# Four weight transfers issued from ScalarE's queue instead of SyncE's in a recommender kernel

### What is the reference?

```python
user = user_emb[user_id]                                  # [2048, 64] from 125000 rows
hr   = hour_emb[hour]
face = scale[:, None, :] * tanh(stack([gender_emb[gender], attr_emb[attribute], age_emb[age]]))
emb  = concat([user, hr, face])                           # 5 x 64 per row
fm   = linear_part + 0.5 * (square(emb.sum(1)) - square(emb).sum(1)).sum(1)
vis  = visual @ visu_w.T + visu_b                         # [2048, 256] x [256, 64]
x    = relu(concat([emb.reshape(B, 320), vis]) @ w1.T + b1)   # 384 -> 512
x    = relu(x @ w2.T + b2)                                # 512 -> 512
x    = x @ w3.T + b3                                      # 512 -> 2
return softmax(fm + x, axis=1)
```

### What was edited?

The transfers of `fold_w`, `hidden1_w` and both halves of `w2` leave SyncE's program and stand at the head of ScalarE's, ahead of its first wait. Sizes, destinations and semaphores stay as they are; the order of the others on SyncE too.

```diff
             sp.dma_start(early[:], small_early).then_inc(early_in, 16)
-            sp.dma_start(fold_w_sb[:], fold_w).then_inc(fold_in, 16)
             sp.dma_start(b1_sb[:], b1_row).then_inc(b1_in, 16)
             sp.dma_start(late[:], small_late).then_inc(late_in, 16)
             sp.dma_start(tab[:, 0:2 * EMB + 2], lookup_tables).then_inc(tab_in, 16)
             rows(0, GROUP, first_in, vis_first_in)
-            sp.dma_start(w1_raw[:], hidden1_w).then_inc(w1_in, 16)
             rows(GROUP, 2 * GROUP, second_in, vis_second_in)
-            for k in range(2):
-                sp.dma_start(w2_raw[:, 2 * k:2 * k + 2, :], w2[:, 2 * k:2 * k + 2, :]).then_inc(w2_in[k], 16)
             sp.dma_start(scale_c[:], scale_cols).then_inc(scale_c_in, 16)
...
+            act.dma_start(fold_w_sb[:], fold_w).then_inc(fold_in, 16)
+            act.dma_start(w1_raw[:], hidden1_w).then_inc(w1_in, 16)
+            for k in range(2):
+                act.dma_start(w2_raw[:, 2 * k:2 * k + 2, :], w2[:, 2 * k:2 * k + 2, :]).then_inc(w2_in[k], 16)
 
             act.wait_ge(early_in, 16)
             nc.scalar.activation(fold_t[EMB:P, 0, :], fold_t[EMB:P, 0, :], ACT.Tanh)
```

### What did one profiled run look like?

How to read it: one execution, slowest core, us unless ns; L and a number is a source line. 1 busy time by engine, 2 the same in 40 slices (tenths; PEclk the granted TensorE clock), 3 DMA queues, 4 the chain that set the end, 5 groups by cost and what they waited for, 6 DMA issues and landing times. The chain is left out here.

```text
span 97.8 us, 1690 instructions
## 1 busy us (share of the span) xinstructions
PE 87.0 (89%) x496; PEld 71.5 (73%) x496; DVE 75.1 (77%) x195; ACT 44.7 (46%) x145; POOL 40.0 (41%) x42
## 2 busy tenths in 40 slices
PE   5999280999999999999999999999999998999900
PEld 1342070877988897889789988988798976989900
DVE  1400954898898699769896989697879999989972
ACT  5203926692682654456265617460855182620000
POOL 2473670777474077777777840000005901100000
PEclk9999999579999999999999999999999999999996
DMA  1989999986389839400000000000000000000000
GB/s 13 320 176 253 241 310 313 241 205 118 35 229 206 46 80 277 97 1 1 1 1 1 1 1 0 0 0 0 0 0 0 0 0 7 0 0 0 0 0 7
DMA packets 5240, 7.78 MB, mean 80 GB/s; under 512 B 1467, under 2 KB 2815, under 8 KB 5236
## 3 DMA queue, kind: packets, MB, share of 16 engines
q1 hardware_dynamic: 4212, 7.19, 23.7%
q0 software_dynamic: 1024, 0.54, 10.6%
HBM read 7.71 MB, written 0.02 MB: 79 GB/s over the span
## 5 line engine op out<-in xcount | busy, mean ns | idle before, releaser
L300 POOL DMA_INDIRECT user_rows<-user_emb,emb_idx x16 | 17.6, 1102 | 13.6 <-DMA user_rows<-user_emb,emb_idx 8.2
L705 PE MATMUL ps_l<-w_hi,h_lo 128*128 128x512 f32 x56 | 22.1, 395 | 0.0
L703 PE MATMUL ps_l<-w_hi,h_hi 128*128 128x512 f32 x56 | 22.1, 395 | 0.0
L704 PE MATMUL ps_l<-w_lo,h_hi 128*128 128x512 f32 x56 | 22.1, 395 | 0.0
L532 DVE SCALAR_TENSOR_TENSOR dot_sink<-hidden,out_b 128x512 f32<-128x512 f32 x28 | 18.3, 691 | 1.8 <-DVE hidden L528 0.2
L306 POOL DMA_INDIRECT fm_rows<-fm_user,fm_idx x16 | 15.8, 986 | 4.9 <-issue 4.9
L528 DVE TENSOR_TENSOR hidden<-ps_l,out_b 128x512 f32<-128x512 f32 x14 | 9.7, 690 | 6.2 <-PE ps_l L705 6.1
L705 PEld LDWEIGHTS ps_l<-w_hi,h_lo 128*128 128x128 f32 x56 | 10.5, 188 | 2.5
L403 ACT ACTIVATE h_hi<-ps_h 128x512 fp32r<-128x512 f32 x16 | 9.5, 599 | 5.8 <-PE ps_h L669 5.8
L704 PEld LDWEIGHTS ps_l<-w_lo,h_hi 128*128 128x128 f32 x56 | 10.5, 188 | 1.9
L703 PEld LDWEIGHTS ps_l<-w_hi,h_hi 128*128 128x128 f32 x56 | 10.5, 188 | 1.9
(11 more groups left out here) (98 smaller groups left out, 177.2 us busy)
## 6 DMA issues: line engine op xcount, KB each, us to landing
vis_in<-visual SPq DMA_DIRECT2D x3, 512.0 KB, 8.0
lookup_in<-lookup_inputs SPq DMA_DIRECT2D x3, 504.0 KB
w_raw<-w SPq DMA_DIRECT2D x2, 512.0 KB, 10.3
out_b<-out_rows SPq DMA_DIRECT2D x1, 768.0 KB, 11.4
fold_w_sb<-fold_w SPq DMA_DIRECT2D x1, 512.0 KB, 3.5
vis_in<-visual SPq DMA_DIRECT2D x2, 256.0 KB, 7.0
lookup_in<-lookup_inputs SPq DMA_DIRECT2D x2, 252.0 KB
user_rows<-user_emb,emb_idx POOLq DMA_INDIRECT x16, 5.7
```

The lines of the kernel that those rows point to most:

```text
L300: nc.gpsimd.indirect_dma_start(out=user_rows[:, t, :], out_offset=None, in_=user_emb, in_offset=bass.IndirectOffsetOnAxis(ap=emb_idx[:, t: ...
L703: nc.tensor.matmul(o, hi, r(w2_hi[:, k, :]), start=(k == 0), stop=False)
L704: nc.tensor.matmul(o, hi, r(w2_lo[:, k, :]), start=False, stop=False)
L705: last = nc.tensor.matmul(o, lo, r(w2_hi[:, k, :]), start=False, stop=(k == KT - 1))
```

### How long did it take before?

| what | before |
|---|---|
| median of 3 runs, us (lowest to highest) | 100.42 (99.72 to 100.6) |
| span of the profiled execution, us | 97.8 |
| mean granted clock of TensorE | 0.973 |
| PE busy | 87.0 us, 89% |
| VectorE busy | 75.1 us, 77% |
| ScalarE busy | 44.7 us, 46% |
| GpSimd busy | 40.0 us, 41% |
| moved | 7.78 MB |
| ScalarE's table load | at 0.74 us, 1.28 us long |

### What happened to the run time?

Slower: a run takes 2.2% more time than it did.

The changed kernel took 102.19 us (median of 4 runs, 101.78 to 102.93), the kernel before in the same rounds 100.5 us (99.72 to 100.6): 1.022 of the time before, 95% interval 1.0147 to 1.0292. Repeated later beside other kernels, the change took 1.031 (1.023 to 1.039). It is slower by 2 to 3%.

What follows compares the result with a forecast made beforehand. The prediction took the arrival of inputs to bound the kernel where the change acts. Gains of 1.0 + 0.8 = 1.8 us, less about 0.3, gave 1.5 us: 100.4 - 1.5 = 98.9 us, 8 times in 10 between 97.2 and 101.6.

Steps and rivals of the forecast that it cites:

- what bounds the kernel there: At start-up the kernel waits for inputs; whatever moves the first second-layer product, at 21.57 us, moves the end as much.
- the issues are hidden on ScalarE: At ScalarE's head, issues cost at most 3.86 us; most is hidden in 4.89 us idle before the first lookup block.
- the wait for w2: ScalarE's 0.83 us wait for w2's second half, until 18.77 us, mostly goes: 0.8 us gained.
- a visual block issued earlier: On SyncE the second visual block is issued about 1.0 us earlier, counted as 1.0 us gained.
- the later fold product and shared bandwidth: Fold product perhaps a microsecond later and two queues sharing the engines: together about 0.3 us lost.
- the strongest way to the other side: w2 ahead of first lookup and visual blocks: 4 us, ScalarE's slack takes 2.58, 1.4 remain: 101.8 us; over 1% slower 0.24.

### Why was the prediction wrong?

The prediction was 98.9 us in a range of 97.2 to 101.6, faster by over 1% with a chance of 0.50. Measured were 102.19 us, 1.022 of the time before: the wrong way, and outside the range.

**The main cause.** w2 came ahead of what is used first. Its two halves, 1 MB that ScalarE used only from 16.79 us on in the kernel before, were issued by 2.60 us, ahead of the first block of lookup inputs (252 KB) at 2.79 us, and took the DMA engines' time from the blocks that start the whole chain. The first lookup block was used at 12.96 us instead of 8.84. Three runs show it. With w2 alone put back at its old place in SyncE's queue, and the other two transfers left on ScalarE, the kernel took 0.9968 (0.9907 to 1.003) of the time before. With everything on SyncE, but w1 and w2 ahead of the first lookup block, it took 1.0541 (1.0407 to 1.0675). With all four on ScalarE, w2 issued behind the first lookup block and SyncE's later transfers held back until half of w2 had landed, it took 0.9952 (0.9906 to 0.9998). So neither the queue nor ScalarE's issues cost the time; the order does. Two more runs bound this. With w2 alone moved to the head of ScalarE's program the kernel took 1.0167 (1.0089 to 1.0245), so the fold weights and w1 may have a part in the loss. With w2 behind the first lookup block, but nothing held back, it still took 1.0182 (1.0085 to 1.0279): the lookup block was used at 8.51 us, and in the profiled execution ScalarE then waited 4.01 us for the second half of w2. The order counts for every transfer, not for the first block alone.

**Right: what bounds the kernel there.** The prediction said that the start-up waits for its inputs, and that whatever moves the loop's first second-layer product moves the end by as much. It starts at 21.57 us before and 24.70 us after, and 76.2 and 76.4 us follow; with w1 and w2 first on one queue it starts at 24.80 us and 76.4 us follow.

**Right: the issues are hidden on ScalarE.** The prediction allowed up to 3.86 us of issue there and a later fold product (the product of the small tables with `fold_w`). The issues took 0.41 + 0.46 + 0.94 = 1.81 us, and the fold product was done earlier than before:

```profile
1.66 0.94 ACTq L371 DMA_DIRECT2D w_raw<-w  x2
5.18 0.31 ACT L375 ACTIVATE early<-early 128x126 f32<-128x126 f32 x1
7.45 1.12 PE L723 MATMUL ps_l<-b_sb 1*126 1x512 f32 x2
```

Its last product ended at 8.57 us, where it ended at 8.13 + 1.12 = 9.25 us before. The tanh that it needs ended at 5.49 us, 1.5 us later than before, without harm.

**Right, but without effect: the wait for w2.** The prediction counted 0.8 us for the wait of 0.83 us for w2's second half. It did go away: the high parts of w2 were made at 20.68 us without a wait. All that stands ahead of them had become later by more.

**The step that failed: an earlier issue was taken for an earlier landing.** The sum gave 1.0 us for a visual block issued earlier and only 0.3 us for the later fold product and shared bandwidth together. The second visual block was indeed issued 0.6 us earlier (5.87 instead of 6.47 us), but the 256 KB visual blocks took 11.9 us to land instead of 7.0. In place of 0.3 us the shared bandwidth put the first lookup block 4.12 us back, and the loop's first second-layer product started 3.13 us later. The sum had no term for that lookup block at all: it kept its use at 8.84 us and took the second visual block for the one that is waited for. The page before had the warning: the DMA engines were busy for nine tenths in most slices from 2.4 us on. Ahead of the first lookup block and with it on SyncE's queue stood 0.62 MB (8.0, 127.5, 2.5, 192.5, 38.6 and 252 KB) and, before, the 0.51 MB of fold weights; after, 1.79 MB had been issued on ScalarE's queue by then. By 12.6 us the engines had moved (63 + 359 + 304 + 259 + 228) x 2.53 = 3.07 MB, and the 252 KB block was still not used.

Something was gained too, which a busy share does not show. These are the stretches from 5 to 9 us, before and after (busy us of PE, PEld, DVE, ACT, POOL, then granted clock, DMA share, GB/s):

```profile
5.00:9.00 4.00, 4.00 (x8) 1.42 (x6) 0.00 (x0) 0.16 (x1) 2.67 (x3) 1.00 1.00 220
5.00:9.00 4.00, 3.75 (x11) 1.22 (x10) 0.00 (x0) 0.48 (x2) 2.94 (x4) 1.00 1.04 310
```

At nearly the same share the engines moved 310 GB/s instead of 220, and by 12.6 us some 3.07 MB instead of about 2.6 (added up from the GB/s line of the page before). What set the rate was not measured. That half megabyte more does not make up for the 1.28 MB of w1 and w2 that are now issued ahead of the first lookup block.

The Trainium skill says what a second issuing engine can save, in "DMA: Bandwidth & Descriptors", section "Issuing engines are not separate DMA queues": "Initiating DMAs on multiple engines concurrently will only save the time on the sequencer it takes to initiate the DMA, which is usually small relative to the DMA itself." The trace agrees on the sizes: ScalarE's four issues took 1.81 us in all, while the landings of the large blocks took from 3.3 us (fold weights) to 11.9 us (visual blocks).

The Trainium skill, "DMA: Bandwidth & Descriptors", section "Queues, rings and completion order", has each DMA engine alternate between the queues it has work for. The landings fit with that: w2 took 7.8 us instead of 10.3 while the visual blocks on the other queue went from 7.0 to 11.9. But they do not need it: with everything on SyncE's queue and w1 and w2 first, the same landings took 7.0 and 9.7 us. No run here shows single turns.

**Where the loss was forecast.** The prediction named this mechanism as the strongest way to the other side, with 4 us of w2 ahead of the first blocks, 2.58 us of them hidden in ScalarE's wait for the second visual block, and 101.8 us; it gave 0.24 to a loss of over 1%. In the trace the lookup block came 12.96 - 8.84 = 4.12 us later. ScalarE then waited 1.18 us more for the first visual block, so that the split of w1 ended at 18.20 us instead of 12.80, 5.4 us late. Of that the old wait of 2.58 us for the second visual block took its part: that block is split 18.19 - 15.38 = 2.8 us later. The products of the first group's front (from its user rows and visual features to the first layer's input) were then waited for (0.97 us), with TensorE at the lower clock, while the old wait of 0.83 us for w2 fell away, and 3.13 us remained at the second-layer product. The medians differ by 1.7 us and the two profiled executions by 3.3 us of span; in the profiled execution of the change's repeat the product started only 1.90 us later than before. So it is partly luck that 101.8 us lies so near to 102.19: the 4 us were right, but the wait for the first visual block and the clock were not in that sum.

**Not in the sum: the clock.** TensorE idled 8.06 us from 9.76 to 17.82 us. Its granted clock fell to 0.50, the 1.2 GHz level, while it idled, and was still there when the first group's products ran. Three windows, one of the kernel before and two of the changed kernel (columns as above):

```profile
17.00:21.00 4.00, 4.00 (x19) 3.16 (x20) 3.49 (x6) 3.14 (x7) 3.03 (x3) 0.57 0.92 236
13.00:17.00 4.00, 0.00 (x0) 0.00 (x0) 2.17 (x5) 2.75 (x11) 2.17 (x2) 0.50 0.98 286
17.00:21.00 4.00, 3.18 (x15) 3.21 (x16) 2.61 (x5) 2.99 (x7) 0.44 (x1) 0.50 0.78 203
```

The kernel before has a dip as well, to 0.57 in 17 to 21 us, behind its idle stretches of 1.99 and 2.41 us, so not all of the low clock is new. With 30 more products on the zeroed tile in the gap the clock stayed at 1.00 and the stretch from the first group's front to the loop's first second-layer product was 6.07 instead of 6.88 us. The kernel then took 1.0172 (1.0091 to 1.0252) of the time before, an interval that overlaps the change's own; 0.8 us is what two traces show, not what the timing proves, and the repeat of the change took 7.57 us for the same stretch.

### What carries over to other kernels?

When the DMA engines are busy throughout the start-up, issuing a transfer earlier or from another engine mostly changes who waits: here about half a megabyte more had moved by 12.6 us, and the first block came 4.1 us later. List the transfers by the time of first use, and keep each large one behind everything that is used before it: here fold weights, w1 and w2 at the head cost 2 to 3%, and w2 later, but beside 768 KB and row blocks sent too early, cost 1.8%. If a second issuing queue is used, the order that one queue gave for nothing has to be made again with waits; with them the kernel was 0.5% faster than before (interval 0.02 to 0.94%), not more. Whether that wait would help as much with everything on SyncE was not tried.

### What did the runs show of the hardware that was not expected?

The time of an issue is not that of the transfer. The same two halves of w2 took 2.84 us to issue on SyncE behind eleven other transfers (at 7.09 us in the kernel before), 0.94 us as ScalarE's third and fourth, and 0.91 us on SyncE as eighth and ninth but before the row blocks. In turn the third lookup block, which took 0.84 us to issue at 12.55 us before, took 2.83 us at 8.98 us in the changed kernel. What limits the issue was not measured.

The gathers of user rows, which GpSimd issues, come later too, and w2 alone does not explain it. GpSimd's wait for the first two (32 KB each) ended at 10.75 us before and at 14.53 us after the change, but at 15.54 us with w2 back on SyncE and only the fold weights and w1 on ScalarE, a kernel that lost no time, and at 12.81 us with everything on SyncE and w1 and w2 first. With w2 on ScalarE behind the first lookup block and the later transfers held back it was 12.74 us. In the changed kernel nothing hung on it: ScalarE took up these rows at 17.38 us without a wait. With w2 back on SyncE ScalarE did wait 3.01 us for them, in the longest of 12 executions. What delays them was not tested.
